# The first attention of a four-layer block moves into the block program of the layers after it

## The edit

The first attention is put into the same Block as the network and the second attention. For that its SBUF tiles get offsets in their shared allocation, and its PSUM tiles are the network's: the projections go to `ps_gate`, attended heads and output products to `ps_up`, scores to `ps_out[0:2]`, transposes to `ps_out[2:4]`. One barrier, the one between the phases, goes. Then work of the network is written into the streams of the attention:

- SP fetches the network's scales and its first two chunks as soon as all queries are made.
- ACT and DVE split the weights of chunk 0 (`open_scalar`, `open_vector`) ahead of their work on the last head.
- The layer norm ahead of the network runs in two parts of four tiles. Part 0 is made beside the last output products, and PE transposes it ahead of the last one. Part 1 is transposed after `make(0, 0, 0)`, which needs the first sequence alone.
- `make(0, 0, 0)` waits, ahead of its up product, for the addition of the last output product, since both use the same PSUM bank.

```diff
-def attention0_phase(nc, m):
+def attention0_phase(nc, m, ctx, block, base, ffn):
...
+    by_cos, by_sin, rotated = (at(what, [P, SEQ], 2048 * w) for w, what in enumerate(("by_cos", "by_sin", "rotated")))
+    attended = pair("attended", [P, BATCH, PER_KV, SEQ], 2 * CHUNK, 16384)
+    wo = pair("wo", [P, PER_KV, D], 6 * CHUNK, 8192)
...
+    query = pair("query", [P, 4, SEQ], GATE_AT, 8192)
+    wq = pair("wq", [P, PER_KV, DC, HD0], RAW_AT, 8192)
+    raw = at("raw", [P, SLOTS, 512], HIDDEN0_AT)
+
+    ps_proj, ps_out = ffn.ps_gate, ffn.ps_up
+    ps_score, ps_turn = ffn.ps_out[:, 0:2, :], ffn.ps_out[:, 2:4, :]
...
         @block.sync
...
             group(KV0 - 1, True)
+        sp.wait_ge(query_made, UNITS)
...
         @block.tensor
...
-            for s in range(4):
-                step(KV0, s)
+        make_out(KV0, 2, 0)
+        make_out(KV0, 2, 1)
+        make_out(KV0, 3, 0)
+        ffn.norm.turn(pe, 0)
+        make_out(KV0, 3, 1)
+        ffn.norm.ready(pe, 0)
...
         @block.vector
...
-            for s in range(GROUP):
+        for s in range(GROUP - 1):
             step(KV0 - 1, s)
-            for s in range(4):
-                step(KV0, s)
+        ffn.open_vector(dve)
+        step(KV0 - 1, GROUP - 1)
+
+        dve.wait_ge(out_added, out_count(KV0 - 1, GROUP - 1, 1))
+        for t in range(QT):
+            take_moments(nc, dve, m, 1, t)
+        add_out(KV0, 2, 0)
+        ffn.norm.shift(dve, 0)
+        add_out(KV0, 2, 1)
+        ffn.norm.invert(dve, 0)
+        for t in range(QT):
+            ffn.norm.normalise(dve, t)
+        add_out(KV0, 3, 0)
+        for t in range(QT):
+            ffn.norm.split(dve, t)
+        dve.wait_ge(out_added, out_count(KV0, 3, 0))
+        for t in range(QT, NT - 1):
+            take_moments(nc, dve, m, 1, t)
+        add_out(KV0, 3, 1)
+        dve.wait_ge(out_added, out_count(KV0, 3, 1))
+        take_moments(nc, dve, m, 1, NT - 1)
+        ffn.norm.shift(dve, 1)
+        ffn.norm.invert(dve, 1)
+        for t in range(QT, NT):
+            ffn.norm.normalise(dve, t)
+        for t in range(QT, NT):
+            ffn.norm.split(dve, t)
+        ffn.norm.normal_free(dve, 1)
...
         @block.scalar
...
-            for s in range(GROUP):
+        for s in range(GROUP - 1):
             step(KV0 - 1, s)
+        act.wait_ge(rotation_split, rotation(KV0 - 1, 4, "query"))
+        ffn.open_scalar(act)
+        step(KV0 - 1, GROUP - 1)
+        for half in range(2):
+            ffn.norm.root(act, half)
+            ffn.norm.round(act, half)
...
 class Ffn0:
...
-        self.norm = LayerNorm(nc, m, ctx, 1, 2, 1, [x[:, k, :] for x in (self.hidden, self.silu) for k in range(2)],
+        self.norm = LayerNorm(nc, m, ctx, 1, 2, 2, [x[:, k, :] for x in (self.hidden, self.silu) for k in range(2)],
...
+    def open_scalar(self, act):
+        self.split_hi(act, 0, 0, 1)
...
+    def open_vector(self, dve):
+        self.copy_columns(dve, 0, 0)
+        self.split_lo(dve, 0, 0)
...
             for out, w in ((self.ps_gate, gate), (self.ps_up, up)):
+                if w is up and isinstance(f, int) and f == 0 and b == 0:
+                    pe.wait_ge(bank_read, reads)
...
-        self.norm.tensor(pe)
         make(0, 0, 0)
+        self.norm.turn(pe, 1)
+        self.norm.ready(pe, 1)
         make(0, 0, 1)
...
 def program(nc, dram, out):
...
-        attention0_phase(nc, m)
-        ffn0_attention1_phase(nc, m)
+            block = layers.enter_context(nc.Block())
+            bank_read, reads = attention0_phase(nc, m, layers, block, base, ffn)
+            ffn0_attention1_phase(nc, m, layers, block, base, ffn, bank_read, reads)
```

More of the change, by code:

```diff
@@ new lines, in wait_output_bank @@
+    def wait_output_bank(pe, g, s, what, half):
+        at = OUTPUTS.index((s, what, half)) - 2
+        gb = g
+        while True:
+            if at < 0:
+                at, gb = at + len(OUTPUTS), gb - 1
+            sb_, before, hb = OUTPUTS[at]
+            if isinstance(gb, int) and gb < 0:
+                return
+            if present(gb, sb_, before):
+                break
+            at -= 2
+        if before == "out":
+            wait(pe, out_added, out_count(gb, sb_, hb))
+        else:
+            wait(pe, attended_split, GROUP * gb + sb_ + 1)
@@ L369, in group @@
                         continue
                     number = len(FIRST_PIECES) + c
[L372 removed]
+                    slot = number % SLOTS
+                    before = (2 if slot == 0 else 1) + len([x for x in range(c) if (len(FIRST_PIECES) + x) % SLOTS == slot])
                     if last:
[L374 to L376 removed]
@@ new lines, in group @@
+                        done = len([x for x in PIECES[:c] if x[0] == "wo"])
+                        before = (2 if slot == 0 else 1) + len(
+                            [x for x in range(c) if (len(FIRST_PIECES) + x) % SLOTS == slot and PIECES[x][0] == "wo"])
+                    else:
+                        done = c
+                    free_for(g, what, which)
+                    split(number, len(FIRST_PIECES) + len(PIECES) * g + done, 2 * g + before + 1, what, which)
+                if SIDE[s] == "keys" and present(g, s, "keys"):
+                    split_rotated(g, s, "keys")
@@ new lines, in ffn0_attention1_phase, with side, side_count @@
+    result_turned, attended_split = sem("result_turned"), sem("attended_split")
+    def side(c, s):
+        what = SIDE1[s % 8]
+        if not isinstance(c, int):
+            return what
+        if what == "out":
+            there = 1 <= c if s < 8 else 0 <= c < CHUNKS1
+        elif what == "query" or s >= 8:
+            there = c < CHUNKS1 - 1
+        else:
+            there = 0 <= c < CHUNKS1
+        return what if there else None
+    def side_count(c, s):
+        if not isinstance(c, int):
+            return STEPS1 * c + s + 2
+        steps = [(-1, k) for k in range(7, STEPS1)] + [(d, k) for d in range(CHUNKS1 + 1) for k in range(8 if d == CHUNKS1 else STEPS1)]
+        return len([x for x in steps if side(*x) and x <= (c, s)])
```

2230 lines of the change are left out of this document (1080 added, 1150 removed).

## What the kernel has to compute

```python
x = hidden_states                                   # (2, 512, 512)
x = x + attention0(layernorm(x), wq, wk, wv, wo)    # 32 heads of 128, 8 key/value heads, rotary, scaled causal scores
x = x + ffn0(layernorm(x), gate, up, down)          # hidden = silu(x @ gate.T) * (x @ up.T), 1792 wide, ternary weights with scales
x = x + attention1(layernorm(x), w_qkv, w_out)      # 32 heads of 16, biases, ALiBi
x = x + moe(layernorm(x), A, B, Wr)                 # 64 experts of rank 16, top 16
layernorm(x) = (x - mean(x)) / sqrt(var(x) + 1e-5)  # over the 512 features of a row
```

## Baseline

| | before |
|---|---|
| median of 3 runs | 1562.07 us (1561.55 to 1562.72) |
| the profiled execution: its own time, and its span | 1563.06 us, 1561.2 us |
| granted TensorE clock, mean over the span | 0.972 |
| busy share of PE, DVE, ACT, POOL | 93%, 65%, 55%, 34% |

### One profiled run, no edit

The page is one execution under the profiler, slowest core; times in us unless marked ns, Lnnn a source line. Parts: engine busy times, 40 slices in busy tenths (PEclk is TensorE's granted clock), DMA queues, the critical chain, the costliest instruction groups (busy, mean ns, idle before and its releaser), DMA issues. The chain is left out here.

```text
span 1561.2 us, 25411 instructions
## 1 busy us (share of the span) xinstructions
PE 1457.9 (93%) x7696; PEld 1205.7 (77%) x7696; DVE 1021.4 (65%) x2547; ACT 857.5 (55%) x2183; POOL 536.8 (34%) x467
## 2 busy tenths in 40 slices
PE   5999999999999999999878999998898999996898
PEld 4788888888888888888767888886677777763686
DVE  7677667676667666676644333354888888897443
ACT  2666555665566665566623333213788888893110
POOL 5473555545556454563300000023513122100500
PEclk9999999999999999999998999998999999996899
DMA  4010010101101010000003111105434344303000
GB/s 165 10 46 21 22 41 20 40 13 31 30 27 34 13 34 27 27 7 7 21 3 106 61 60 59 36 14 94 95 75 102 75 99 78 73 10 111 7 21 28
DMA packets 37517, 71.98 MB, mean 46 GB/s; under 512 B 4992, under 2 KB 5376, under 8 KB 36864
## 3 DMA queue, kind: packets, MB, share of 16 engines
q1 hardware_dynamic: 29664, 55.35, 11.4%
q0 software_dynamic: 7776, 15.73, 6.1%
HBM read 60.58 MB, written 10.49 MB: 46 GB/s over the span
## 5 line engine op out<-in xcount | busy, mean ns | idle before, releaser
L805 ACT ACTIVATE a_probs<-a_probs,a_least 128x512 f32<-128x512 f32 (+3 forms) x256 | 143.0, 560 | 164.8 <-DVE a_least L685 157.8
L411 POOL TENSOR_TENSOR a_rotated<-a_by_cos,a_by_sin 128x512 f32<-128x512 f32 x80 | 103.4, 1292 | 231.2 <-DVE a_by_sin L708 229.1
L693 DVE TENSOR_TENSOR a_probsT_lo<-a_ps_turn,a_probsT_hi 128x512 fp32r<-128x512 f32 (+3 forms) x256 | 118.6, 484 | 69.7 <-ACT a_probsT_hi L813 68.2
L813 ACT CAST a_probsT_hi<-a_ps_turn 128x512 fp32r<-128x512 f32 (+3 forms) x256 | 101.4, 426 | 99.0 <-PE a_ps_turn L562 98.9
L1703 ACT ACTIVATE a_probs<-a_probs,a_least 128x128 f32<-128x128 f32 (+3 forms) x256 | 142.1, 560 | 2.3 <-issue 1.3
L1591 DVE CUSTOM_DVE_ANT_0 a_probs<-f_ps_gate,a_causal 128x128 f32<-128x128 f32 (+3 forms) x256 | 116.7, 486 | 30.1 <-PE f_ps_gate L1448 20.2
L865 ACT ACTIVATE a_probs<-a_probs,a_inverse 128x128 f32<-128x128 f32 (+3 forms) x256 | 123.1, 553 | 8.6 <-DVE a_inverse L718 7.5
L685 DVE CUSTOM_DVE_ANT_0 a_probs<-a_ps_score,a_causal 128x512 f32<-128x512 f32 (+2 forms) x192 | 101.1, 551 | 30.8 <-PE a_ps_score L66 30.7
L421 POOL TENSOR_TENSOR a_query_lo<-a_rotated,a_query_hi 128x512 fp32r<-128x512 f32 x64 | 82.5, 1290 | 107.9 <-ACT a_query_hi L825 107.9
L64 PE MATMUL a_ps_proj<-xT_hi,a_wq_hi 128*128 128x512 f32 x256 | 109.1, 426 | 1.6 <-DVE a_values_lo L713 1.6
L1599 DVE TENSOR_TENSOR a_probsT_lo<-f_ps_out,a_probsT_hi 128x384 fp32r<-128x384 f32 (+1 forms) x192 | 108.9, 596 | 2.3 <-ACT a_probsT_hi L1712 2.2
(11 more groups left out here) (276 smaller groups left out, 4132.0 us busy)
## 6 DMA issues: line engine op xcount, KB each, us to landing
a_raw<-in_wq SPq DMA_DIRECT2D x36, 256.0 KB, 2.7
a_raw<-in_wo SPq DMA_DIRECT2D x36, 256.0 KB, 2.6
a_stacked_q<-a_spill_q POOLq DMA_DIRECT2D x48, 128.0 KB, 4.8
a_stacked_k<-a_spill_k POOLq DMA_DIRECT2D x24, 256.0 KB, 4.9
f_raw<-in_gate SPq DMA_DIRECT2D x14, 256.0 KB, 2.7
f_raw<-in_up SPq DMA_DIRECT2D x14, 256.0 KB, 3.0
f_raw<-in_down SPq DMA_DIRECT2D x14, 256.0 KB, 3.5
a_raw<-in_wk SPq DMA_DIRECT2D x12, 256.0 KB, 2.9
```

The lines of the kernel that those rows point to most:

```text
L411: nc.gpsimd.tensor_tensor(rotated[:], by_cos[:], by_sin[:], ALU.add).then_inc(rotation_added, 1)
L693: nc.vector.tensor_tensor(probsT[1][:, t % 2, 0:w], ps_turn[:, t % 2, 0:w], probsT[0][:, t % 2, 0:w].bitcast(F32), ALU.subtract).then_inc( ...
L805: nc.scalar.activation(tile, tile, ACT.Exp, bias=least[:, slot, i:i + 1], scale=-1.0, accum_out=total[:, slot, i:i + 1]).then_inc(exp_done, 1)
```

## Timing with the edit

The edit saved 1.2% of the run time.

The changed kernel took 1544.63 us (median of 4 runs, 1542.08 to 1546.88), the kernel before, run beside it, 1562.39 (4 runs, 1561.55 to 1565.99). The ratio is 0.9881, interval [0.9858, 0.9905]. The profiled execution took 1543.09 us, its span is 1541.4, its clock 0.978.

A forecast was written before the change was run, and what follows sets the result against it. PE sets the pace except at the dip between first attention and network, where it waits for the serial norm and weights. 12.2 us saved there, taken off 1562.07, gives 1549.9 us; range 1548.0 to 1553.5.

The forecast's parts named there:

- The seam: Between first attention and network: make(0,·,1) starts 12.2 us earlier, 26.3 us from 812.40 becoming 14.1.
- The last head hides the weights: Early weight casts and subtractions ahead of the last head delay nothing: DVE's splits have 1.8 us or more of cover.
- Part 0: First norm half at the seam: 16 transposes 1.75 us, last output product 2.8, branch 0.1, gate half 2.7.
- The bank: Up half of make(0,·,0) waits for the last output addition: done by 819.7 against PE's 819.8, fits barely.
- Part 1: Second norm half: shift to first tile 0.44 to 1.72 us, transposes from 822.5, then 2 us of PE waiting.
- What is late next: Network's chunk 1, behind the norm: casts and subtractions end by 828.6, PE needs them at 831.9, 3 us spare.
- All of it reaches the end: Behind make(0,·,1), network, second attention and experts: the whole 12.2 us reaches the end of the span.
- The waits behind, such as that for in_slope: Rival, second attention: transfers or engines late on their own account take up the gain; half taken up gives 1556; chance 0.05.
- The clock rival: Rival: PE's clock falls at the new 2 us wait ahead of make(0,·,1), costing 0 to 2.3 us; chance 0.33.
- Ahead of 812.40* nothing should move: First attention up to the last output product: its time stays the same if the last head's work is hidden.
- the prediction's own sign of being wrong: Wrong if the stretch ahead of 812.4 changes by more than 1 us, among other signs.
- The first attention gets faster or slower by its new places: Rival, first attention's new SBUF places and banks: up to 9 us won, chance 0.04, or 15.3 lost, chance 0.03.

The follow-up runs named there:

- e16: Changed kernel with the norm's second half transposed ahead of make(0,0,0) instead of behind it: 1549.39 us, ratio 0.9902 to the kernel before.
- e12: Changed kernel with chunk 0's weights rounded and split behind part 0 of the norm, not ahead of the last head: 1548.62 us, ratio 0.9913 to before.
- e11: Changed kernel with attended 32 bytes higher and its neighbours above moved by 256 bytes: 1550.38 us, ratio 0.9919 to the kernel before.
- e3: Kernel before with both the SBUF and the PSUM places of the changed kernel, seam untouched: 1558.06 us, ratio 0.9973.
- e2: Kernel before with the first attention's SBUF tiles at the changed kernel's offsets, banks as before: 1557.39 us, ratio 0.9972.
- e6: e2 with attended exchanged with the queries and their weights, 98 KB higher, still at a multiple of 256 bytes: 1557.16 us, ratio 0.9958 to before.
- e10: e6 with attended 256 bytes higher, no longer at wo's remainder of 2048 bytes: 1558.05 us, ratio 0.9969 to the kernel before.
- e1: Kernel before with the first attention's PSUM tiles in the changed kernel's banks, all else as before: 1561.08 us, ratio 0.9994.
- e5: Kernel before with a 32-byte pad ahead of probsT and attended, so attended starts 128 over a multiple of 256: 1561.96 us, ratio 0.9992.
- e7: e6 with attended 32 bytes further on, nothing else: 1560.74 us, ratio 0.9987 to the kernel before.
- e9: e6 with attended 128 bytes higher and raw 448 bytes higher to make room: 1560.81 us, ratio 0.9987 to the kernel before.

## Looking back

### Why the prediction was right, and where it failed

**The seam was right, term by term.** Forecast 12.2, measured 12.59.
- *The last head hides the weights.* DVE's five instructions were done at 788.04 and both splits behind them at 789.19; PE wanted the first at 791.34, a cover of 2.2 us where 1.8 was worked out. The pieces were there: ACT cast the first one at 785.38 with no idle ahead of it.
- *Part 0.* Transposes to the next product 1.67 us (forecast 1.75), the last output product 2.81 (2.8), no branch time to be seen (0.1), gate half 2.72 (2.7).
- *The bank.* The addition ended at 811.80, PE came at 812.27: "fits, barely" was 0.1 us of cover and is 0.47.
- *Part 1.* Shift to first tile 0.66, near the lower end of 0.44 to 1.72; no wait ahead of the second turn; then 1.89 idle for xT_lo, forecast 2. e16 confirms make(0,·,0) as the cover, e12 the early weights.
- *What is late next.* Nothing was: the steps go on at 0.23 behind 818.80.
- *All of it reaches the end.* Behind make(0,·,1) the two profiles differ by 0.12 us. That it is so little is luck, since this stretch varies by 6 us over the 18 profiles. The medians say it better: e11 and e3, each with only one of the two effects, are 12.9 us below the kernel before and 13.3 above the changed kernel. The waits behind, such as that for in_slope, did not eat the gain.

**The clock rival** (0.33) did not come true in four profiles of the changed kernel, nor in e11's; it did in e12, behind the same 1.89 us, in another kernel. Six profiles neither bear out nor refute a chance of a third; its price, forecast as up to 2.3, is 1.6. The rule of the Trainium skill, "TensorE: Matmul & The Clock Gate", section "Part 4: PE-mode transpose", that transposes do not count as work, would have made it near certain; five profiles of six speak against that.

**The step that failed** is the first of the working, "*Ahead of 812.40* nothing should move". Something did: 5.05 us between the keys of the third group and the last but one output product. By the prediction's own sign of being wrong, more than 1 us ahead of 812.4, it is wrong there. It had looked only at engines and queues in that stretch. It had the right mechanism among its rivals, "The first attention gets faster or slower by its new places", even with the right matmuls (the 768 of the output products), but gave the gain 0.04, and sized it from a row that mixes the start of a product into its steps: 0.239 against 0.227 for "up to 9 us". Without the start the step was 0.2337 before and 0.2281 after, 768 x 0.0056 = 4.3 us. The medians of e2, e3, e6 and e10 put it at 4 to 7 us, e11 against the changed kernel at about 5. Forecast 1549.9, less 0.4 for the seam and about 5 for the place, is 1544.5; measured 1544.63. That it meets so closely is luck: the price of the place is known to a us or two. Two slips in the prediction's small sums change nothing: the four chances named for "faster by more than that" add up to 0.94, not 0.93, and the clock rival at its lowest price gives 1549.9, not 1551.

What the trace of before could have told: the same kernel has long 512-wide products at two steps, 0.2337 for those on `attended` and 0.228 for the keys' and values', both at full clock and with no idle inside. (The queries' products have only six matmuls, and the slow start weighs in their mean of 0.236.) That difference asks for a reason, and the operands' start addresses follow from the code of both kernels.

**Where the rest of the gain is.** From the keys of the third group to the third of the last four output products the profiles of kernels with an unaligned `attended` (its start not a multiple of 256 bytes) take 673.9 to 675.4 us (before, e1, e5, e7, e9), those with an aligned one 669.1 to 671.7 (e2, e3, e6, e10). A part of the scatter is one wait of 1.1 to 1.3 us for POOL between 775 and 781 us, which half of all 18 profiles have, the first one of the changed kernel among them and the one of before not:

```profile
776.27 0.50 PE L64 MATMUL ps_up<-a_wo_hi,a_attended_hi 128*128 128x512 f32 x1 [1.20 <-POOL a_wo_lo L399]
```

Before and e2 both lack this wait and differ in places alone: 674.2 and 669.2 us. Summed from start to start, without waits, the products on `attended` take 3.8 us less in e2, those of probabilities and values 1.1, those of the queries 0.6; the keys' and values' take 0.4 more. e7 and e9, with `attended` unaligned and `probsT` aligned, have 1.6 us of the second and third of these, which is about what their times lie below that of before.

**What stays open.** Why the queries' matmuls step less, and the keys' and values' more, is not explained: all their weights start at a multiple of 256 in both kernels. Whether the start of `attended` counts by itself or its distance to `wo` modulo 256 was not tried, nor were other remainders. Nor is it shown why the address counts: the trace has no event for a read of SBUF.

### What to carry to other kernels

When tiles move to other addresses, compare the start-to-start step of equal matmuls, not their durations, and look at where the operands start: here a multiple of 256 bytes for the stationary one was worth 2.4% of each matmul. A norm cut in two, with an independent product between the halves, hides all of the second half but its last splits. A forecast for a change that does two things (order and places) needs a term for each.

### What the runs showed of the hardware that was not expected

- A float32 matmul of 128x512 with its stationary operand at a multiple of 256 bytes takes a step of 0.228 us, at 128 over it 0.232, at 32 or 96 over it 0.233 to 0.234. The move to other banks (e1) left the step at 0.2337.
- The moving operand's start shows too: one step in the product of probabilities and values is 0.233 us with it at 96 over a multiple of 256 (before, e1), 0.229 at 128 over (e5), 0.227 to 0.228 at a multiple (all others).
- The same wait of 1.89 us behind 16 transposes left the clock at full speed in five profiles and was followed by 3 us at 1.2 GHz in a sixth (e12).
- One kernel's executions differ by up to 2.5 us in the first 135 us alone, and the clock differs there (granted 0.83 and 0.70 at 40 to 50 us in two executions of the changed kernel).
